# The first group's maxima moved among the projection's matmuls, gate and up weights on 128 partitions, an earlier first gate, one mask matmul per bank

## The diff under test

Eleven of the first group's max units, with the turn of their maxima, go between the second half's score and value matmuls of the projection; the rows made of them are loaded ahead of the next group's parts. The loads and stores of the parts are put in another order, and half of the ones for the keys are filled later. Gate and up weights are laid on 128 partitions (11 pieces of 128 columns) in place of 88 (8 of 256), and are turned 4 pieces at a time. The first tile's gate goes into the planned part, and waits for the gate and up weights alone. The mask is added by one matmul over all heads of a bank.

```diff
-        self.sources = {"g": (w_gate, 8), "u": (w_up, 8), "d": (w_down, 2)}
-        self.rows = {"g": WROWS, "u": WROWS, "d": P}
-        self.cols = {"g": 8 * D, "u": 8 * D, "d": 2 * F}
+        halves = [w.rearrange("r (c k) -> (r c) k", c=DC) for w in (w_gate, w_up)]
+        self.sources = {"g": (halves[0], HALF_ROWS), "u": (halves[1], HALF_ROWS), "d": (w_down, 2)}
         self.w, self.v2, self.amax, self.s22, self.rinv = {}, {}, {}, {}, {}
...
-            self.w[k], self.v2[k] = (room.take(nm, [self.rows[k], self.cols[k]], n=1)[0] for nm in ("w", "v2"))
-            self.amax[k], self.s22[k], self.rinv[k] = (x[0:self.rows[k], 0:self.cols[k] // BLK] for x in scales[k])
+            self.w[k], self.v2[k] = (room.take(nm, [P, WCOLS], n=1)[0] for nm in ("w", "v2"))
+            self.amax[k], self.s22[k], self.rinv[k] = scales[k]
...
         for k, out in (("g", wgT), ("u", wuT)):
-            for c in range(DC):
-                for i in (0, 4):
-                    self.turns.append((k, [j * D + c * P for j in range(i, i + 4)], P,
-                                       out[:, c, i * WROWS:(i + 4) * WROWS]))
+            for i in range(0, HALF_ROWS, 4):
+                starts = [j * P for j in range(i, min(i + 4, HALF_ROWS))]
+                self.turns.append((k, starts, P, out[:, :, i * P // DC:(i + len(starts)) * P // DC]))
...
-        n = self.cols[k] // 4
+        n = WCOLS // 4
...
+    def store(eng, u, i):
+        e = FIRST_CHUNKS[i]
+        lo = HQ * DH if e % 2 == 0 else 0
+        eng.wait_ge(s["part2_ready"], u * NCH + i + 1)
+        eng.dma_start(parts_v[e, u, lo:P], part[u][lo:P, :, e, :]).then_inc(stored[i // 2][u], 16)
+
     def sync(sp):
+        def load(u, i, j):
+
+            e, terms = FIRST_CHUNKS[i], (Q_TERMS, K_TERMS)[i]
+            sp.wait_ge(s[f"part{j}_ready"], u * NCH + i + 1)
+            for r in range(TERMS):
+                if terms[r] == j:
+                    sp.dma_start(qk_first[:, i][term_rows(r), u, :],
+                                 part[u][0:HQ * DH, j, e, :]).then_inc(first_loaded[u], 16)
+
         for u in range(NU):
-            for i, e in enumerate(FIRST_CHUNKS):
-                lo = 0
-                if e % 2 == 0:
-                    lo = HQ * DH
-                    dst, terms = qk_first[:, e // 2], (Q_TERMS, K_TERMS)[e // 2]
-                    for j in range(3):
-                        sp.wait_ge(s[f"part{j}_ready"], u * NCH + i + 1)
-                        for r in range(TERMS):
-                            if terms[r] == j:
-                                sp.dma_start(dst[term_rows(r), u, :],
-                                             part[u][0:lo, j, e, :]).then_inc(first_loaded[u], 16)
-                sp.wait_ge(s["part2_ready"], u * NCH + i + 1)
-                sp.dma_start(parts_v[e, u, lo:P], part[u][lo:P, :, e, :]).then_inc(stored[i // 2][u], 16)
+            for i, j in ((0, 0), (0, 1), (1, 0), (0, 2), (1, 1), (1, 2)):
+                load(u, i, j)
+            for i in range(2):
+                store(sp, u, i)
...
-    def last_parts(pool):
+    def last_parts(pool, two_ones):
         for u in range(NU):
+            if u == 1:
+                pool.wait_ge(s["part2_ready"], NCH)
+                two_ones(2)
...
-        for u in range(NU):
-            for i in range(NCH):
-                cut(u, i)
-            add_bias(u)
+        for i in range(NCH):
+            cut(0, i)
+        add_bias(0)
+        maximum(0)
+        cut(1, 0)
+        maximum(1)
+        cut(1, 1)
+        maximum(2)
+        maximum(3)
+        cut(1, 2)
+        maximum(4)
+        maximum(5)
+        cut(1, 3)
+        for i in range(6, EARLY_UNITS):
+            maximum(i)
+        rows()
+        add_bias(1)
...
+        def scores(u, i):
+            if i == 0:
+                pe.wait_ge(s["xT_copied"], 2 * u + 2)
+            e = FIRST_CHUNKS[i]
+            need(pe, s["rest_ready"], (u - 1) * NCH + i + 1)
+            for c in range(DC):
+                ins = nc.tensor.matmul(ps_qk[:, i, :], w_sb[:, c, e * P:(e + 1) * P],
+                                       xT[u][:, c, :, :].rearrange("p a t -> p (a t)"),
+                                       start=(c == 0), stop=(c == DC - 1))
+            ins.then_inc(s["qk_done"], 1)
+
+        def values(u, a):
+            if u == 1:
+
+                pe.wait_ge(s["rest_ready"], NCH + 1 + a // 2)
+            for c in range(DC):
+                ins = nc.tensor.matmul(ps_v[u][:, a, :], xT[u][:, c, a, :], w_sb[:, c, 2 * D:3 * D],
+                                       start=(c == 0), stop=(c == DC - 1))
+            if a == A4 - 1:
+                ins.then_inc(s["v_done"], 1)
...
         pe.wait_ge(w_v_loaded, 16)
-        values(0)
-        scores(1)
-        values(1)
+        for a in range(A4):
+            values(0, a)
+        scores(1, 0)
+        maximum(0)
+        scores(1, 1)
+        maximum(1)
+        maximum(2)
+        scores(1, 2)
+        maximum(3)
+        maximum(4)
+        scores(1, 3)
+        maximum(5)
+        maximum(6)
+        values(1, 0)
+        maximum(7)
+        maximum(8)
+        values(1, 1)
+        for i in range(9, EARLY_UNITS):
+            maximum(i)
+        turn_maxima()
+        values(1, 2)
+        values(1, 3)
...
+FIRST_PE_STEP = ("turn o", TURN_O), ("up", UP_), ("turn on", TURN_O), ("proj", PROJ), ("turn x", TURN_X)
...
-        put("pe", "turn x", r, 200, ("pool", "xq", r), ("act", "onT", step))
+        put("pe", "turn x", r, 200, ("pool", "xq", r), ("act", "onT", step - 1))
         put("act", "xqT", r, 350, ("pe", "turn x", r))
+
+    put("pe", "gate", 0, 3500, ("act", "xqT", 0))
+    key = ("pe", "feed gate", 0, 0)
+    eng, cost, after, rank, line = t[key]
+    t[key] = eng, cost, after + [k for k, task in t.items() if k[0] == "act" and task[4] == "e"], (
+        NQ - 1 + 0.01 * TURN_X, "turn o", TURN_X + 1), line
     return t
...
+    eng, cost, after, rank, line = t["pe", "feed gate", 0, 0]
+    t["pe", "feed gate", 0, 0] = eng, cost, after + [("dve", "wcopy", 0, WIDE_TURNS - 1)], rank, line
...
+BEFORE_PLAN = [("max", 0, i) for i in range(EARLY_UNITS)] + [("turn", 0, 0)]
+assert len(BEFORE_PLAN) % DENSE_BANKS["m"] == 0
+DENSE_SEQ["m"] = {key: i for i, key in enumerate(BEFORE_PLAN + sorted(DENSE_SEQ["m"], key=DENSE_SEQ["m"].get))}
...
+    def max_unit(pe, n, i):
+        g = n % RING
+        heads, q, k0, kw, _ = MAX_UNITS[i]
+        if n == 0 and i == 0:
+            consts_there(pe)
+
+            pe.wait_ge(done["xT_copied"], 2 * UNITS)
+            pe.wait_ge(done["part2_ready"], 4)
+        if n == 0 and i in (0, MAX_HALF + 1):
+            pe.wait_ge(qk_loaded[0][i // (MAX_HALF + 1)], QK_LOADS * 16)
+        if n > 0 and i == 0:
+            pe.wait_ge(qk_loaded[n], QK_LOADS * 16)
+        if n == 0 and i == 1:
+            pe.wait_ge(done["v_ready"], 1)
+        need(pe, s["m_taken"], bank_clear("m", "max", n, i))
+        out = bank_of("m", "max", n, i)[:, 0:len(heads) * kw].rearrange("p (h k) -> p h k", k=kw)
+        for e, h in enumerate(heads):
+            ins = mul(out[:, e, :], tokens(qs[g], KROWS, h, q * P, P), tokens(ks[g], KROWS, h, k0, kw), e == 0)
+        if k0 + kw == (q + 1) * P:
+
+            ins = mul(out[:, :, kw - P:kw], ident_b[:, :],
+                      mask[:, :].unsqueeze(1).to_broadcast([P, len(heads), P]), False)
+        ins.then_inc(s["m_made"], 1)
...
-        def max_unit(n, i):
-            g = n % RING
-            heads, q, k0, kw, _ = MAX_UNITS[i]
-            if n == 0 and i in (0, MAX_HALF + 1):
-                pe.wait_ge(qk_loaded[0][i // (MAX_HALF + 1)], QK_LOADS * 16)
-            if n > 0 and i == 0:
-                pe.wait_ge(qk_loaded[n], QK_LOADS * 16)
-            if n == 0 and i == 1:
-                pe.wait_ge(done["v_ready"], UNITS)
-            need(pe, s["m_taken"], bank_clear("m", "max", n, i))
-            diag = k0 + kw == (q + 1) * P
-            for e, h in enumerate(heads):
-                out = bank_of("m", "max", n, i)[:, e * kw:(e + 1) * kw]
-                ins = mul(out, tokens(qs[g], KROWS, h, q * P, P), tokens(ks[g], KROWS, h, k0, kw), True)
-                if diag:
-
-                    ins = mul(out[:, kw - P:kw], ident_b[:, :], mask[:, :], False)
-            ins.then_inc(s["m_made"], 1)
...
+        load_rows(sp, 0, 0)
...
-                if n == 1 and dst is qs[n]:
-                    load_rows(sp, 0, 0)
...
-                pe.wait_ge(weights.copied, len(weights.turns))
+                pe.wait_ge(weights.copied, WIDE_TURNS)
...
+            if k.r == 0:
+                pe.wait_ge(weights.copied, len(weights.turns))
...
-            def step(at):
-                for kind, lag in order:
+            def step(n, at):
+                for kind, lag in FIRST_PE_STEP if order is FEED_ORDER["pe"] and n == FILL_STEPS else order:
                     if (k := at(lag)):
...
+                def two_ones(r):
+                    fill_ones(r)
```

(99 more changed lines are left out.)

92 lines of the change are left out of this document (39 added, 53 removed).

## The program it belongs to

```python
def _L0_attn_a_ref(x, W_qkv, b_qkv, W_o, b_o):
    qkv = x @ W_qkv.T + b_qkv          # 16 heads of 16
...
    scores = jnp.einsum('bhqd,bhkd->bhqk', Q, K) / np.sqrt(D_HEAD)
    attn = jax.nn.softmax(scores + causal, axis=-1)
...
    return O @ W_o.T + b_o
def fp4_linear(x, w):
    return jnp.einsum('bsk,nk->bsn', fp4_quant_dequant(x), fp4_quant_dequant(w))
...
x = x + _L0_attn_a_ref(_layernorm(x), ...)       # x: 8 x 1024 x 256
x = x + _L0_ffn_ref(_layernorm(x), ...)          # silu(gate) * up, 704 wide, then down
x = x + _L0_attn_b_ref(_layernorm(x), ...)
x = x + _L0_ffn_ref(_layernorm(x), ...)
```

## The kernel as it stood

| | |
|---|---|
| time, median of 3 runs | 494.35 us (493.57 to 520.32) |
| profiled execution, its own time | 493.3 us |
| profiled execution, span of the slowest core | 491.5 us |
| TensorE (PE) busy | 434.2 us, 88% of the span |
| VectorE (DVE) busy | 367.2 us, 75% |
| ScalarE (ACT) busy | 228.6 us, 47% |
| GpSimd (POOL) busy | 179.8 us, 37% |
| chain that ended last | PE 68%, DVE 12%, issue 6%, SPq 4% |

### Profiler output for the unedited kernel

One profiled execution on the slowest core, in us unless ns is written; L12 is line 12 of the kernel. 1 busy time (PEld: TensorE's weight loads), 2 busy tenths in 40 slices (PEclk: granted clock), 3 DMA queues, 4 the chain that ended last, 5 costly groups with the idle time before them and its releaser, 6 DMA issues.

```text
span 491.5 us, 8803 instructions; the slowest of 8 cores (485.6 to 491.5 us)
## 1 busy us (share of the span) xinstructions
PE 434.2 (88%) x3296; PEld 255.7 (52%) x3296; DVE 367.2 (75%) x754; ACT 228.6 (47%) x441; POOL 179.8 (37%) x227
## 2 busy tenths in 40 slices
PE   1998889999799798888999996599999977889997
PEld 1552323443323354556777745376664444567775
DVE  4349697899989857699988797646874174899882
ACT  3640415678467477235335355135547733334331
POOL 1771200215834615144323366005445741343221
PEclk9996788999979889999999999679999998999999
DMA  7356623020200300500000056666000000000001
GB/s 175 116 156 186 172 79 92 2 61 2 60 2 1 96 30 0 155 0 1 0 3 0 0 155 201 174 173 162 6 5 3 1 0 2 1 0 13 22 12 43
DMA packets 22072, 29.07 MB, mean 59 GB/s; under 512 B 5246, under 2 KB 18686, under 8 KB 21326
## 3 DMA queue, kind: packets, MB, share of 16 engines
q1 hardware_dynamic: 16296, 23.46, 17.2%
q10 hardware_dynamic: 5734, 5.05, 3.7%
HBM read 20.14 MB, written 6.59 MB: 54 GB/s over the span
## 4 chain that ended last, share of the span: by engine, by line
PE 68%; DVE 12%; issue 6%; SPq 4%; DMA 3%; ACT 3%; POOL 3%; ACTq 0%; POOLq 0%; DVEq 0%
PE bank L1188 19%; PE bank L2051 14%; PE bank L1671 13%; PE bank L2125 7%; DVE aA_nmax L1126 4%; PE bank L764 3%; PE bank L2080 3%; PE bank L2110 2%; PE bank L2064 1%; SPq L639 1%; SPq L297 1%; PE bank L560 1%; DMA x_sb<-x 1%; PE bank L1744 1%; SPq L1091 1%
## 5 line engine op out<-in xcount | busy, mean ns | idle before, releaser
L1167 ACT ACTIVATE aA_prob<-bank 128x512 f32<-128x512 f32 (+1 forms) x152 | 77.0, 582 | 62.1 <-PE bank L1188 61.5
L1188 PE MATMUL bank<-qk_qk 99*128 99x512 bf16 (+7 forms) x384 | 96.5, 362 | 10.3 <-DVE aA_nmax L1126 3.7
L1126 DVE TENSOR_REDUCE aA_nmax<-bank 128x1 f32<-128x512 f32 (+3 forms) x152 | 90.3, 652 | 12.0 <-PE bank L1188 11.6
L1188 PEld LDWEIGHTS bank<-qk_qk 96*128 96x128 bf16 (+1 forms) x384 | 35.0, 102 | 71.7 <-DVE aA_nmax L1126 32.5
L1107 POOL TENSOR_SCALAR_AFFINE_SELECT aA_prob<-aA_prob 128x512 f32<-128x512 f32 x32 | 26.1, 827 | 77.3 <-ACT aA_prob L1167 77.3
L1671 PE MATMUL bank<-qk_qk 96*32 96x160 bf16 (+7 forms) x784 | 44.6, 254 | 0.5 <-ACT aB_prob L1629 0.2
L1188 PE MATMUL bank<-aA_prob,vq 128*32 128x512 f32 (+3 forms) x384 | 41.8, 511 | 1.8 <-POOL aA_prob L1107 1.8
L1629 ACT ACTIVATE aB_prob<-bank 128x512 f32<-128x512 f32 (+1 forms) x64 | 33.2, 574 | 17.4 <-PE bank L1671 17.0
L1671 PEld LDWEIGHTS bank<-qk_qk 96*32 96x32 bf16 (+3 forms) x784 | 27.0, 107 | 19.4 <-issue 8.7
L1513 POOL TENSOR_SCALAR_AFFINE_SELECT aB_prob<-aB_prob 128x512 f32<-128x512 f32 x32 | 20.4, 637 | 38.5 <-ACT aB_prob L1629 38.5
L1533 DVE TENSOR_REDUCE aB_nnear<-bank 128x3 f32<-128x480 f32 (+1 forms) x44 | 25.9, 636 | 8.1 <-PE bank L1671 8.0
(11 more groups left out here) (217 smaller groups left out, 864.3 us busy)
## 6 DMA issues: line engine op xcount, KB each, us to landing
qk_qk<-parts_A SPq DMA_DIRECT2D x36, 128.0 KB, 2.9
qk_qk<-parts_B SPq DMA_DIRECT2D x36, 128.0 KB, 2.9
parts_B<-pB_part ACTq DMA_DIRECT2D x10, 256.0 KB, 3.2
qk_qk<-pA_part SPq DMA_DIRECT2D x24, 64.0 KB, 2.0
parts_A<-pA_part SPq DMA_DIRECT2D x4, 384.0 KB, 3.8
pB_tab<-rope_d SPq DMA_DIRECT2D x1, 1536.0 KB, 8.4
qk_qk<-parts_B SPq DMA_DIRECT2D x24, 64.0 KB, 3.0
x_sb<-x SPq DMA_DIRECT2D x4, 256.0 KB, 6.4
```

The source lines that it names most:

```text
L1126: nc.vector.tensor_reduce(dst, src, AX.X, ALU.max, negate=True).then_inc(s["m_taken"], 1)
L1167: nc.scalar.activation(dst, src, ACT.Exp, scale=SCALE).then_inc(s["e_taken"], 1)
L1188: return nc.tensor.matmul(out, lhsT, rhs, start=start, stop=True, skip_group_check=True)
```

## A guess before measuring

Where the change acts first, TensorE was taken to set the end only by waiting. Maxima 6, weights 3 and early gate 2 + 1 sum to 12 us off 494.35 us: 482.5 us predicted, range 474 to 489 us.

## Measured

Change in run time: -1.1%.

The changed kernel takes 488.3 us (median of 4 runs, 487.18 to 489.61) where the kernel before takes 493.96 us; the ratio is 0.989 (95% interval 0.9856 to 0.9924), 1.1% faster. The ratios leave disturbed runs out and the medians do not, so kernels are compared by ratios here, each to the kernel before on its own chip; 0.01 is 4.9 us.

The account below looks back on a forecast made before the run.

Parts of the forecast that it names:

- The early gate gives 3 us: First tile's gate, waiting for the last wdT copies: moving it ahead gives 2 us in the first layer, perhaps 1 in the second.
- Wide weights show 3 us of 4 us saved on VectorE: Gate and up passes: some 0.7 us less in each of three, 4 us in all, of which 3 us should show.
- The first exponential at 43 us, 8.5 us earlier; 2 us go back, 6 us remain: Start of first attention: maxima between score matmuls bring the exponential 8.5 us earlier; second half's maxima take back about 2.
- The merged mask streams the same columns: nothing: Mask matmuls of the attention: the merged mask streams the same columns, so it was given no gain.
- way to the other side: Early attention: low clock moves onto the exponentials, interleaved maxima hold up scores; 6 us eaten, 8 more lost, 496 us.

## Looking back

### Why the prediction came out as it did

The change made the kernel 1.1% faster (ratio 0.989, 488.3 against 493.96 us). The forecast was 482.5 us, 12 us faster, and its range of 474 to 489 us held the time, but the gain was less than half of the forecast. **The main cause of the outcome: the gate and up weights on 128 partitions bring about 12 us by themselves (with nothing but them the kernel before took 482.99 us, ratio 0.9756), and the early gate gives more than half of it back (without it the changed kernel took 482.14 us, ratio 0.9752, so it costs 1.4% or 6.8 us); the early maxima and the merged mask end at nothing.** In ratios times 494 us: 12 + 0 - 6.8 is 5 us, as measured. Each term is known to some 2 us. That the time fell into the range was luck: the weights brought 9 us more than forecast, the gate 10 us and the maxima 6 us less.

1. *"The early gate gives 3 us."* This step failed, and by its sign: it cost 6.8 us. Three things were overlooked. First, the wait that it was to fill, on the copies of the down weights at 197.79 us, was gone without it. With nothing but the wide weights, the down weights were turned among the last value products (from 184.11 us on core 3, before from 195.30 us on core 0), and from the last rows of maxima to the fifth turn of the attention's output it took 27.8 us, in the kernel before 31.1 us. Second, the gate's new place in TensorE's order: its eight matmuls, 2.60 us on seven cores, stood behind 1.08 us of idle time ahead of the last 16 value products, and with it the turns of the down weights had been made to wait for the attention's last output. With the gate put back these turns ran among the last exponentials, and the same stretch took 27.8 us in place of 33.3. Core 2, the slowest, had a granted clock of 0.83 in 180 to 190 us and a gate of 4.30 us besides, but the other seven cores lost this time at a granted clock of 1.00. Third, the old place: the step that the gate left is bound by the chain from the projection through VectorE, GpSimd and ScalarE to the next turn. TensorE's idle time there grew from 1.09 to 3.45 us, by 2.36 us, about the 2.60 us of the gate that had stood there. With up moved behind the projection in that one step, the idle time was 1.09 us again, and the kernel took 484.75 us (ratio 0.9787), 1.0% less than the changed one. How the 6.8 us divide between the places was not measured apart; by the medians of one profile each, 5.5 us lie ahead of the fifth turn and 1.2 us between it and the seventh. In the second layer a gain, forecast as 1 us, is not shown: from the last value product to the seventh turn it took 26.0 us with the early gate and 26.8 us without it, which is less than the cores differ among themselves (25.0 to 28.1 us).

2. *"Wide weights show 3 us of 4 us saved on VectorE."* The place was right and the size wrong by four times. The passes themselves shrank as estimated: the 2.27 us reduction to 1.60, the 2.28 us passes to 1.61, the reciprocal from 0.95 to 0.70 us, 4.5 us over both matrices. What was missing is what these passes did to others. The forecast priced a pass by its own time and then took something off; here it was worth more than its own time. The traces point to two things. The passes, GpSimd's work beside them and the rows that TensorE waits for lay in one chain, and TensorE came out of the wait at a granted clock of 0.75 in 130 to 140 us (1.00 with wide weights): from the fifth to the last rows of maxima it took 63.3 us before and 55.3 us with the wide weights alone, 8 us. And the earlier turns of the down weights gave some 3 us more up to the fifth turn. How much of the 8 us is the shorter passes and how much the order that the planner makes of their new figures (it put the scales of the up matrix behind the seventh rows) was not separated. The lengthened instructions alone are not the whole of it: the changed kernel with weights on 88 partitions again took 497.54 us and 64 us from the fifth to the last rows, with no lengthened cast at the sixth rows, but with their loads delayed behind the load of the up weights.

3. *"The first exponential at 43 us, 8.5 us earlier; 2 us go back, 6 us remain."* It came 4.2 us earlier, at 46.6 us. The rows were ready not near 40 but at 42.8 to 44.2 us on cores 0 to 3, where the granted clock was 0.81 in 30 to 40 us; on cores 4 to 7, with 1.00, they were ready at 40.9 to 41.3 us, but their loads stood behind the stores of the parts in SyncE's queue and went out from 41.7 to 43.0 us. Then all of the 4.2 us went back, not 2 us. With the gate put back, the second rows of the first group were ready at 66.9 us, exactly as in the kernel before. The chains of waits show how. All 38 maxima of the group must be done before its second rows. The forecast took the second half's maxima as done when the first exponential started at 51.79 us; in fact 20 to 22 of the 38 were, so 9 to 11 of the second half's 27. In the changed kernel only 14 to 16 are. Exponentials and value products now fill TensorE first, and the maxima on which the second rows hang stand behind 11.17 us of them. The kernel with the early gate undone:

```profile
47.05 11.17 PE bank L1144 x58
58.25 6.28 DVE aA_nmax L1187 x11
...
66.52 0.20 DVE aA_rows L1196
```

   and the kernel before:

```profile
51.79 8.84 PE bank L1188 x46
60.66 4.29 DVE aA_nmax L1126 x7
...
66.94 0.19 DVE aA_rows L1141
```

   The first exponential was the wrong end to price; the second rows were the next wait, and the maxima ahead of them and TensorE's work had only changed order. Inside the changed kernel the early maxima are still worth some 4.7 us: with the eleven maxima behind the projection again it took 493.2 us (ratio 0.9986), and the second rows came at 69.4 us. There too the loads of the first rows go out ahead of the next group's, so the exponentials start with 16 maxima done. Which part of the new order costs what the early maxima bring was not tried.

4. *"The merged mask streams the same columns: nothing."* Right: with one mask matmul per head again the ratio was 0.9885, against 0.989.

5. The forecast's way to the other side was that the low clock of 40 to 50 us falls on the exponentials. In part it did move: over the cores the granted clock was 0.67 to 0.96 in 40 to 50 us (before 0.50 to 0.80), and 0.52 to 0.83 in 60 to 70 us (before 0.76 to 1.00). It did not bring what that way allowed for, as the second rows came no later than before (65.8 against 66.9 us); whether it took part of the early maxima's gain was not tried.

The miss on the weights nearly hid the one on the maxima: at the last rows of maxima the changed kernel was 9.5 us ahead where maxima and weights together were to bring 9, but by the weights alone.

### What to carry to other kernels

Before a block of work is moved into a gap, ask whether another part of the change already removes the wait that it is to fill, and which chain bounds the step that it leaves: if that is not its own engine, the step stays as long and the engine only idles there, and with what else its new place delays the move can cost more than the block. A pass on the path of several engines is worth more or less than its own duration; look at what waits behind it and at which instructions of its neighbours are longer than usual beside it. And follow a gain to the next wait that ends last, not to the first instruction that starts earlier.

### What the runs showed of the hardware that was not expected

VectorE and GpSimd slow one another down by several times. A 16x128 cast from SBUF to SBUF took 1.64 to 1.65 us on all eight cores beside GpSimd's work, against 0.21 us usual, and GpSimd's clear took 2.66 us beside a 2.28 us VectorE pass over two SBUF inputs, against 0.63 us. The Trainium skill, in "GPSIMD Engine Reference", section Specifications, says that GpSimd shares its SBUF interfaces with VectorE and contends with VectorE instructions that have two SBUF inputs or run in a mode that uses two ports; the trace agrees with it on the pass with two inputs (2.66 us against 0.63).

Small loads landed late beside a large one. With the changed kernel's weights on 88 partitions again, the loads of the sixth rows (4 KB each) landed 4.3 to 6.5 us after issue while the 704 KB load of the up weights was in flight (on core 5 from 126.27 to 133.04 us), and 1.7 us after issue in the changed kernel, where that load was through before them.

A short stand of TensorE can be followed by slower work. Behind the 3.45 us of idle time in the first fixed step the eight matmuls of the next gate took 4.06 to 4.23 us on seven cores (core 2: granted clock 0.77 in 200 to 205 us), but 2.53 us on the eighth, behind the same stand, at a granted clock of 1.00. Behind 1.09 us of idle time they took 2.53 us.
